# Down projection of the second mixture as three products of split parts, with GpSimd and ScalarE making the parts

### What does this kernel compute?

```python
def _L1_ffn_ref(x, gate_w, gate_b, shared_wg, shared_wu, shared_wd, experts_wg, experts_wu, experts_wd):
    I, E, TOP_K = 128, 16, 2
    def _mlp(x, wg, wu, wd):
        return jnp.einsum('bsi,id->bsd', jax.nn.silu(x @ wg) * (x @ wu), wd)
    router_logits = jax.nn.sigmoid(x @ gate_w + gate_b)
    expert_values, expert_indices = jax.lax.top_k(router_logits, k=TOP_K)
    expert_values = expert_values / jnp.sum(expert_values, axis=-1, keepdims=True)
    hg = jnp.einsum('bsd,edi->bsei', x, experts_wg)
    hu = jnp.einsum('bsd,edi->bsei', x, experts_wu)
    all_outputs = jnp.einsum('bsei,eid->bsed', jax.nn.silu(hg) * hu, experts_wd)
    selected = jnp.take_along_axis(all_outputs, expert_indices[..., None], axis=2)
    expert_weighted = jnp.sum(expert_values[..., None] * selected, axis=2)
    return x + _mlp(x, shared_wg, shared_wu, shared_wd) + expert_weighted
...
    x = x + _L1_xattn_ref(_layernorm(x, axis=-1), ctx_1024, ctx_1024, ...)
    x = x + _L1_attn_ref(_layernorm(x, axis=-1), ...)
    x = x + _L1_ffn_ref(_layernorm(x, axis=-1), ...)
    return x
```

### What does the change do?

The down products of experts 0 to 14 are each replaced by three products of parts. Each factor is written as hi + lo, where hi is the value rounded to the type float32r and lo the rest, also stored as float32r; computed are hi*hi, hi*lo and lo*hi. GpSimd makes the parts of the weights, two experts at a time (a copy and a subtraction of 128 x 512), in eight steps placed around its two inverse square roots lnE and lnF. ScalarE makes the hi part of the hidden values, and GpSimd their lo part, for each expert within the mixture. The load of `wdn` becomes three loads. Experts 15 and 16 keep the float32 product. The new tiles lie over dead ones (`wdn_lo` over `wdn`, `wdn_hi` over `wo0` and `qT0_hi`, `hid_hi` over `kn`).

```diff
+DOWN_SPLIT = 15
...
+        wdn_lo = place("wdn_lo", [P, E1 + 1, D], F32R, r_k)
...
@@ -197,6 +202,9 @@
         sm = new("sm", [P, 400])
         half = new("half", [P, 16])
         hid = place("hid", [P, AHEAD + 1, 2, P], F32, r_p)
+        hid_lo = place("hid_lo", [P, AHEAD + 1, 2, P], F32R, r_p)
+        hid_hi = place("hid_hi", [P, AHEAD + 1, P], F32R, r_kn)
+        wdn_hi = [place(f"wdn_hi{n}", [P, 8, D], F32R, at) for n, at in enumerate((r_wo0, r_q_hi))]
         assert top[0] <= nc.sbuf_usable_end, (top[0], nc.sbuf_usable_end)
 
         banks = [ctx.enter_context(nc.psum_tensor(f"bank{i}", [P, 512], F32)) for i in range(4)]
@@ -332,7 +340,9 @@
                 es = slice(2 * n, min(2 * n + 2, E1 + 1))
                 load("wgu", wgu[:, es], t["wgu"][:, es])
             sp.wait_ge(sem("score1"), TILES)
-            load("wdn", wdn[:], t["wdn"])
+            for n in range(3):
+                es = slice(6 * n, min(6 * n + 6, E1 + 1))
+                load(f"wdn{n}", wdn[:, es], t["wdn"][:, es])
             sp.wait_ge(sem("exp_sum"), E1 + 1)
             sp.dma_start(t["out"], xs[:]).then_inc(sem("stored"), 16)
             sp.wait_ge(sem("stored"), 16)
@@ -435,8 +445,27 @@
                 pool.tensor_tensor(oT[:, hf, b, :], turned_v[:, 0:T], turned_v[:, T:2 * T],
                                    ALU.add).then_inc(sem("pv_read1"), 1)
 
-            for name in ROOTS[ROOTS.index("lnE"):]:
-                rsqrt(name)
+            def split_down(*pairs):
+
+                for n in pairs:
+                    es = slice(2 * n, min(2 * n + 2, DOWN_SPLIT))
+                    hs = slice(2 * n % 8, 2 * n % 8 + es.stop - es.start)
+                    hi = wdn_hi[n // 4][:, hs]
+                    loaded(pool, f"wdn{n // 3}")
+                    then(pool, pool.tensor_copy(hi, wdn[:, es]), "wdn_split", 2 * n + 1)
+                    pool.tensor_tensor(wdn_lo[:, es], wdn[:, es], hi.bitcast(F32),
+                                       ALU.subtract).then_inc(sem("wdn_split"), 1)
+
+            split_down(0)
+            rsqrt("lnE")
+            split_down(1, 2, 3, 4, 5)
+            rsqrt("lnF")
+            split_down(6, 7)
+            for n in range(DOWN_SPLIT):
+                h = n % (AHEAD + 1)
+                pool.wait_ge(sem("hid_hi"), n + 1)
+                pool.tensor_tensor(hid_lo[:, h, 1], hid[:, h, 1], hid_hi[:, h].bitcast(F32),
+                                   ALU.subtract).then_inc(sem("hid_lo"), 1)
 
 
         @block.tensor
@@ -887,13 +916,22 @@
                     mm.then_inc(sem("exp_gu"), 1)
                 if n >= AHEAD:
                     m = n - AHEAD
-                    if m == 0:
-                        loaded(pe, "wdn")
-                    pe.wait_ge(sem("exp_h"), m + 1)
+                    h = m % (AHEAD + 1)
                     if m >= 4:
                         pe.wait_ge(sem("exp_sum"), m - 3)
-                    pe.matmul(dn_bank(m)[:, 0:D], hid[:, m % (AHEAD + 1), 1, :], wdn[:, m, :],
-                              start=True, stop=True).then_inc(sem("exp_dn"), 1)
+                    if m < DOWN_SPLIT:
+                        pe.wait_ge(sem("wdn_split"), 2 * (m // 2) + 2)
+                        pe.wait_ge(sem("hid_hi"), m + 1)
+                        hi, whole = hid_hi[:, h], wdn_hi[m // 8][:, m % 8]
+                        pe.matmul(dn_bank(m)[:, 0:D], hi, whole, start=True, stop=False)
+                        pe.matmul(dn_bank(m)[:, 0:D], hi, wdn_lo[:, m], start=False, stop=False)
+                        pe.wait_ge(sem("hid_lo"), m + 1)
+                        mm = pe.matmul(dn_bank(m)[:, 0:D], hid_lo[:, h, 1], whole, start=False, stop=True)
+                    else:
+                        loaded(pe, "wdn2")
+                        pe.wait_ge(sem("exp_h"), m + 1)
+                        mm = pe.matmul(dn_bank(m)[:, 0:D], hid[:, h, 1, :], wdn[:, m, :], start=True, stop=True)
+                    mm.then_inc(sem("exp_dn"), 1)
 
 
         @block.scalar
@@ -1088,12 +1126,26 @@
 
             act.wait_ge(sem("g_logit"), 1)
             act.activation(s_("g_tanh", E1), s_("g_logit", E1), ACT.Tanh, scale=0.5).then_inc(sem("g_tanh"), 1)
+
+            def hid_high(n):
+
+                h = n % (AHEAD + 1)
+                act.wait_ge(sem("exp_h"), n + 1)
+                if n > AHEAD:
+                    act.wait_ge(sem("exp_dn"), n - AHEAD)
+                act.activation(hid_hi[:, h], hid[:, h, 1], ACT.Copy).then_inc(sem("hid_hi"), 1)
+
             for n in range(E1 + 1):
                 act.wait_ge(sem("exp_gu"), n + 1)
                 if n > AHEAD:
                     act.wait_ge(sem("exp_h"), n - AHEAD)
                 act.activation(hid[:, n % (AHEAD + 1), 0, :], gu_bank(n)[:, 0:P], ACT.Tanh,
                                scale=0.5).then_inc(sem("exp_tanh"), 1)
+                if n == AHEAD:
+                    for m in range(AHEAD - 1):
+                        hid_high(m)
+                if AHEAD <= n <= DOWN_SPLIT:
+                    hid_high(n - 1)
 
 
         @block.vector
```

More of the change, by code:

```diff
@@ L117, in build @@
         assert ((E1 + 1) * KT * 2 * F1 + 4 * KT * D) * 4 <= 8 * KT * B * S + 16 * KT * 512
-        wo0 = new("wo0", [P, 8, D])
+        r_wo0 = region(4 * 8 * D)
+        wo0 = place("wo0", [P, 8, D], F32, r_wo0)
         r_k = region(4 * 4 * B * S)
@@ L150, in build @@
         qT0_lo = place("qT0_lo", [P, B, H0, T], F32R, r_q)
-        qT0_hi = new("qT0_hi", [P, B, H0, T], F32R)
+        r_q_hi = region(4 * B * H0 * T)
+        qT0_hi = place("qT0_hi", [P, B, H0, T], F32R, r_q_hi)
         rw0 = new("rw0", [P, KT, E0])
@@ L159, in build @@
         consts = new("consts", [P, NCONST])
-        kn = new("kn", [P, 4, D])
+        r_kn = region(4 * 4 * D)
+        kn = place("kn", [P, 4, D], F32, r_kn)
         ksq = new("ksq", [P, 2, HK0, D0 + 1])
```

### What does the profiler show before the change?

One profiled execution on the slowest core, in us unless ns is written; L12 is line 12 of the kernel. 1 busy time (PEld: TensorE's weight loads), 2 busy tenths in 40 slices (PEclk: granted clock), 3 DMA queues, 4 the chain that ended last, 5 costly groups with the idle time before them and its releaser, 6 DMA issues.

```text
span 203.3 us, 4545 instructions
## 1 busy us (share of the span) xinstructions
PE 189.7 (93%) x1792; PEld 146.8 (72%) x1792; DVE 133.2 (66%) x285; ACT 109.6 (54%) x226; POOL 60.5 (30%) x77
## 2 busy tenths in 40 slices
PE   7799999988999999999999999899999987799993
PEld 6567868636667777889887896356777765699992
DVE  2467377679877984165345826898889443587774
ACT  2666755779677773044255257898888513022210
POOL 1238997799920000021010006950202210100000
PEclk9999999999999999999999999999999999999999
DMA  5999000000000000590000000799102800000000
GB/s 175 385 408 403 13 3 3 2 0 3 0 3 0 3 3 0 196 410 16 0 3 0 2 2 0 293 411 344 45 3 55 370 20 0 0 0 5 0 0 26
DMA packets 5044, 18.33 MB, mean 90 GB/s; under 512 B 920, under 2 KB 1824, under 8 KB 4256
## 3 DMA queue, kind: packets, MB, share of 16 engines
q1 hardware_dynamic: 5024, 18.05, 23.4%
HBM read 17.91 MB, written 0.13 MB: 89 GB/s over the span
## 4 chain that ended last, share of the span: by engine, by line
PE 64%; DVE 10%; issue 9%; ACT 5%; POOL 5%; DMA 4%; SPq 2%; POOLq 0%; DVEq 0%
PE bank L611 7%; PE bank L649 7%; PE wide L590 6%; PE wide L709 5%; PE bank L485 5%; PE bank L502 5%; PE wide L563 5%; DVE nmx L1166 4%; DMA ctx_raw<-in_ctxT 4%; PE bank L709 4%; PE bank L656 4%; PE bank L467 4%; ACT prob L952 3%; POOL krs L358 2%; PE wide L796 2%
## 5 line engine op out<-in xcount | busy, mean ns | idle before, releaser
L1166 DVE TENSOR_REDUCE nmx<-wide 128x1 f32<-128x1024 f32 x32 | 38.7, 1222 | 8.1 <-PE wide L590 4.7
L952 ACT ACTIVATE prob<-wide,nmx 128x1024 f32<-128x1024 f32 x32 | 35.7, 1114 | 9.1 <-DVE nmx L1166 8.7
L611 PEld LDWEIGHTS bank<-consts,prob 64*128 64x128 f32 x480 | 18.5, 138 | 14.6 <-issue 11.7
L350 POOL TENSOR_TENSOR sm<-sm,half 128x1 f32<-128x1 f32 x8 | 4.4, 552 | 72.8 <-DVE sm L1113 67.4
L611 PE MATMUL bank<-consts,prob 64*128 64x64 f32 x480 | 20.8, 225 | 2.5 <-DVE pt L1193 1.1
L1193 DVE COPY pt<-bank 128x512 f32<-128x512 f32 x30 | 20.5, 683 | 3.5 <-PE bank L611 3.4
L962 ACT ACTIVATE pt<-bank 128x512 f32<-128x512 f32 x30 | 17.9, 597 | 6.1 <-PE bank L611 5.8
L358 POOL TENSOR_TENSOR krs<-kss,half 128x4 f32<-128x4 f32 x16 | 17.0, 1069 | 7.4 <-DVE kss L1149 7.4
L649 PE MATMUL bank<-pt,vals 128*64 128x256 f32 x128 | 15.7, 383 | 0.0
L467 PE MATMUL bank<-wkv_hi,ctx_hi 128*128 128x512 f32 x32 | 11.2, 431 | 1.2 <-ACT ctx_hi L1004 1.2
L923 ACT ACTIVATE kT<-bank,cols 128x512 f32<-128x512 f32 x8 | 5.5, 688 | 12.4 <-PE bank L485 12.4
(11 more groups left out here) (236 smaller groups left out, 415.5 us busy)
## 6 DMA issues: line engine op xcount, KB each, us to landing
wgu<-in_wgu SPq DMA_DIRECT2D x8, 512.0 KB, 6.3
wdn<-in_wdn SPq DMA_DIRECT2D x1, 2176.0 KB, 8.9
w<-in_w SPq DMA_DIRECT2D x2, 1024.0 KB, 8.8
ctx_raw<-in_ctxT SPq DMA_DIRECT2D x3, 512.0 KB, 8.4
wq<-in_wq SPq DMA_DIRECT2D x1, 1024.0 KB, 7.6
wo<-in_wo SPq DMA_DIRECT2D x1, 1024.0 KB, 12.1
watt<-in_watt SPq DMA_DIRECT2D x1, 1024.0 KB, 4.7
wkv_raw<-in_wkv SPq DMA_DIRECT2D x1, 640.0 KB, 9.4
```

What stands on the lines that cost most here:

```text
L611: mm = pe.transpose(turned_bank(l, i, x)[:, kt * T:(kt + 1) * T], prob[at, i % 3, kt * P:(kt + 1) * P], ident[at, at])
L952: act.activation(prob[:, i % 3], scores(l, i)[:], ACT.Exp, bias=nmx[:, l, i:i + 1], accum_out=sums[:, l, i:i + 1]).then_inc(sem(f"exp{l}"), 1)
L1166: dve.tensor_reduce(nmx[:, l, i:i + 1], scores(l, i)[:], AX.X, ALU.max, negate=True).then_inc(sem(f"nmx{l}"), 1)
```

### How long did it take before?

| | us |
|---|---|
| median of 3 runs | 205.83 (205.7 to 205.87) |
| the profiled execution, its own time | 205.08 |
| its span in the trace | 203.3 |
| TensorE matmul busy | 189.7 (93%) |
| VectorE busy | 133.2 (66%) |
| ScalarE busy | 109.6 (54%) |
| GpSimd busy | 60.5 (30%) |

### What was predicted before the run?

The prediction took TensorE as the mixture's bottleneck; 1.1 us waiting for expert 0's parts plus 0.6 us of GpSimd's order minus 0.95 us saved by cheaper products gave +0.75 us, 206.6 us, range 205.8 to 207.4.

### What happened to the run time?

Run time went up by 0.95%.

The change makes the kernel slower: its median is 206.87 us over 11 executions, against 205.43 us of the kernel before beside it. The ratio of the comparison is 1.0095, with a 95% interval of 1.0069 to 1.0122; the quotient of the two medians, 1.0070, lies at the lower end of that interval. The profiled execution of the kernel after took 208.88 us, with a span of 207.1 us, 3.8 us longer than the trace of before.

A forecast was written before the change was run, and what follows sets the result against it.

The forecast's parts named there:

- The gain of the products: Mixture, TensorE: three float32r products at 0.36 us replace 0.43 us of float32; 0.08 us an expert, 0.95 us over 12.
- The wait for expert 0's parts: Mixture's start: expert 0's down product waits for its hi and lo parts; 1.1 us lost that TensorE can't win back.
- GpSimd's order delaying lnF's root by 0.6 us: Between GpSimd's roots lnE and lnF: five pairs of weights, 10.1 us together, make lnF's root and all after 0.6 us late.
- The pair ahead of lnE being free: Before lnE's root: the pair should fit GpSimd's idle time, if the load's first third has landed by about 162.
- The sum: Whole kernel: 1.1 us of wait plus 0.6 of order minus 0.95 of gain, +0.75 us, giving 206.6 us.

### Why the time rose, and where the prediction was right and wrong

The main cause of the slower kernel is contention of two engines, not the new products. GpSimd's copies and subtractions on the weights hold up VectorE instructions that stand on the path: the one that writes oT, the last output of the cross attention, took 1.01 us instead of 0.28, the one on att and consts in the self attention 0.88 instead of 0.29, the one that writes zn, the output of the layer norm lnF, 0.67 instead of 0.41, together 1.58 us. Two runs show it from both sides. The kernel before with the weight split on GpSimd alone, and the old float32 products, took 1.0108 (1.0077 to 1.0139) of before, as much as the whole change with 1.0095 (1.0069 to 1.0122), and the three instructions were as long as in the change. The change with nearly all of the weight split left out, one pair that starts only when lnF's output is transposed (zT), took 1.0002 (0.9976 to 1.0027), and the three took their old times.

By the Trainium skill, page "SBUF — State Buffer", section "SBUF: two separate sides", GpSimd and VectorE share one pair of SBUF ports; whichever starts first holds it for the whole instruction, and on VectorE's side this concerns instructions with two SBUF inputs or in a mode that uses both ports. The trace agrees: oT's and att's instruction have two SBUF inputs and ended 0.08 and 0.15 us after a 1.27 us subtraction, while the one on xs, with one of its inputs in PSUM, started 0.36 us into a subtraction and kept its 0.48 us. zn behind lnF, from SBUF to SBUF, took 0.67 instead of 0.41 us beside a copy; the same operation behind lnE, read from PSUM beside a copy, kept its 0.54 us.

Point by point:

- **The gain of the products: right.** The prediction took three float32r products at 0.36 us in place of 0.43 us of float32, 0.08 us an expert and 0.95 us over 12 experts. The stretch from expert 4's projections to the last ones fell from 16.81 to 15.80 us, 1.01 us.
- **The wait for expert 0's parts: right.** It forecast 1.1 us, since the hi part waits for the tanh of expert 3 and the lo part for the hi part. The chain shows 1.45 us where 0.43 stood, 1.02 us more, and with expert 0 kept in float32 it was 0.43 again. Gain and wait cancel, which is what the run at 1.0002 measures.
- **GpSimd's order delaying lnF's root by 0.6 us: wrong.** This is the step that failed. The prediction put five pairs of weights between the two roots, at 1.93 us and 0.1 of handover each, and so had the root wait for GpSimd's own program. The pairs took 1.90 to 1.96 us from start to start and ended 10.1 us after lnE's root had started; in the kernel before lnF's root followed lnE's after 10.06 us. The order alone would thus have cost about 0.1 us. And as VectorE itself was 0.59 us late on att, the root waited 0.52 us for its input and none for the pairs. A cost did stand there, but by another mechanism: what a busy GpSimd does to VectorE's own instructions.
- **The pair ahead of lnE being free: wrong for the same reason.** It did fit into GpSimd's idle time (ended at 163.91, the root's input came at 165.7), and cost 0.73 us all the same, through VectorE's oT. With this pair held back until oT was written, that instruction took 0.28 us and the path from it to lnE's zn was 0.52 us shorter (the time alone, at 1.0079 with an interval of 1.0047 to 1.0112, doesn't tell the two apart). Idle time of one engine was read as if it were free of the other.
- **The clock: not foreseen.** With zn 0.26 us longer, TensorE's pause ahead of the transposes of lnF's output is 0.73 us and not 0.47. In the change and the four other kernels where a copy met zn, 17 of 49 executions had a mean clock of 0.991 or 0.992; in the two where the pair waited for zT, 2 of 23, and in the kernel before 1 of 51. In the three traces that have it, TensorE worked at 1.2 GHz for about three microseconds of the first projections, which cost 1.63 or 1.64 us. That the pause is the cause is made likely by these counts, not shown: moving the pair also removes GpSimd's other work from that stretch.
- **The sum.** +0.75 us was forecast; the medians give +1.44, the interval of the ratio 1.4 to 2.5 us. In the eight executions at full clock the median is 206.79 us, 1.36 above before, near the 1.58 us of the three instructions; the three at lower clock (207.48 to 209.02 us) have a median 2.1 us above that. That 206.87 us came close to the forecast 206.6 is in good part luck: the forecast began from 205.83 us for before, while before took 205.43 us in the same comparison, and a wrong term of 0.6 us stood in for 1.58 us. The clock came on top.

### What carries over to other kernels?

Before work goes to an idle GpSimd, look at what VectorE does beside it: every instruction of VectorE with two SBUF inputs, or a plain copy-like one between SBUF tiles, that falls into a GpSimd instruction on SBUF may wait for its end, so long GpSimd instructions (here 1.27 us) belong where VectorE reads PSUM or is off the path, or must be cut short. A pipeline that gains little per step (0.08 us here) can't pay for a longer way to its first item: let the first one keep the short way, as expert 0 in float32 did. And moving contending work only helps if the new place is free of the path as well; moved behind zT, the two pairs there held up the route's instructions instead and took the gain back, while a single pair at the same place cost nothing.

### What did the runs show of the hardware that was not expected?

- Even tiny VectorE instructions can be held: with the pairs behind lnF moved behind zT, the one on 128x16 took 0.94 us instead of 0.17, and a cast of 128x2 took 0.61 instead of 0.17, beside a subtraction. Not all are: in the change a reciprocal of 128x1 that started 0.06 us into a copy kept its 0.15 us.
- What is left of the subtraction decides, not only its presence: with expert 0 in float32 the first one took 0.72 us and was within 0.2 us of its end (163.08) when oT's instruction started at 162.90, and that kept its 0.28 us.
- TensorE's clock level can differ from one execution of a kernel to the next: of the change's 11 executions 8 stayed at 0.998 or above and 3 show 0.991 or 0.992, with the same program; the traced one of these fell to 1.2 GHz for about three microseconds. In the five kernels that show it often, the medians of the two groups lie 1.3 to 2.1 us apart.
